# ScalarE's order of casts, copies and sums in the first step of an image pair, in a Winograd convolution

**Trace summary.** The page is one execution under the profiler, slowest core; times in us unless marked ns, Lnnn a source line. Parts: engine busy times, 40 slices in busy tenths (PEclk is TensorE's granted clock), DMA queues, the critical chain, the costliest instruction groups (busy, mean ns, idle before and its releaser), DMA issues.

```text
span 1473.2 us, 49748 instructions
## 1 busy us (share of the span) xinstructions
PE 1398.6 (95%) x21676; PEld 1078.6 (73%) x21676; DVE 1346.2 (91%) x2420; ACT 912.3 (62%) x1538; POOL 146.8 (10%) x133
## 2 busy tenths in 40 slices
PE   1499999999999999999999999999999999999997
PEld 0377777777777777777777777877777777777776
DVE  7989999999989999899999989999999899999994
ACT  6266584856748476674947658385674947658442
POOL 1020020201102020020202002020010202002000
PEclk9999999999999999999999999999999999999999
DMA  6364748557375655838557475755738466474542
GB/s 188 115 160 121 215 122 232 130 169 200 98 237 134 192 150 134 226 98 247 137 172 187 103 221 134 207 145 142 233 85 254 129 179 170 121 221 116 134 112 90
DMA packets 85084, 237.99 MB, mean 162 GB/s; under 512 B 14720, under 2 KB 14848, under 8 KB 78720
## 3 DMA queue, kind: packets, MB, share of 16 engines
q1 hardware_dynamic: 84864, 234.79, 57.3%
HBM read 79.17 MB, written 77.07 MB: 106 GB/s over the span
## 4 chain that ended last, share of the span: by engine, by line
DVE 42%; ACT 20%; PE 14%; DMA 11%; issue 8%; SPq 4%; POOL 0%; ACTq 0%; DVEq 0%; POOLq 0%
PE ps L371 10%; DMA out<-xt 7%; ACT unread L466 6%; DVE va L706 6%; DVE xt L746 6%; DVE diff L671 6%; PE ps L388 4%; DVE vr L706 4%; DMA xt<-x 4%; DVE v L695 4%; ACT unread L450 4%; DVE v L693 3%; DVE v L697 2%; ACT va L519 2%; ACT prod L531 2%
## 5 line engine op out<-in xcount | busy, mean ns | idle before, releaser
L371 PE MATMUL ps<-va,ua 128*64 128x454 f16 (+2 forms) x6930 | 655.0, 334 | 30.1 <-DVE va L706 15.8
L371 PEld LDWEIGHTS ps<-va,ua 128*64 128x64 f16 x6930 | 384.2, 110 | 206.5 <-DVE va L706 16.3
L388 PE MATMUL ps<-va,ua 128*64 128x227 f16 (+1 forms) x6912 | 360.6, 249 | 0.3 <-ACT prod_r L536 0.3
L531 ACT ACTIVATE prod<-ps,unscale 128x336 f32<-128x336 f32 (+1 forms) x384 | 221.6, 581 | 216.5 <-PE ps L371 214.0
L388 PEld LDWEIGHTS ps<-va,ua 128*64 128x64 f16 x6912 | 311.9, 110 | 23.3 <-ACT prod_r L536 0.6
L371 PE MATMUL ps<-st,ur 128*64 128x454 f16 (+2 forms) x2310 | 260.2, 333 | 0.0
L536 ACT ACTIVATE prod_r<-ps,unscale 128x448 f32<-128x448 f32 (+1 forms) x192 | 112.1, 584 | 183.7 <-PE ps L388 183.3
L706 DVE SCALAR_TENSOR_TENSOR va<-v,rstd,va 128x1008 f16<-128x1008 f32 (+1 forms) x128 | 184.2, 1439 | 45.1 <-ACT va L519 45.1
L519 ACT ACTIVATE va<-v,rstd 128x1008 f16<-128x1008 f32 (+1 forms) x128 | 162.8, 1272 | 66.1 <-DVE v L699 66.1
L671 DVE TENSOR_TENSOR diff<-xt 128x896 f32<-128x896 f32 (+1 forms) x192 | 185.5, 966 | 0.3
L746 DVE SCALAR_TENSOR_TENSOR xt<-part,biases,xt 128x1792 f32<-128x1792 f32 (+3 forms) x128 | 183.7, 1435 | 0.1
(11 more groups left out here) (88 smaller groups left out, 1380.5 us busy)
## 6 DMA issues: line engine op xcount, KB each, us to landing
xt<-x SPq DMA_DIRECT2D x32, 1232.0 KB, 9.0
st<-vr SPq DMA_DIRECT2D x192, 171.1 KB, 3.4
out<-xt SPq DMA_DIRECT2D x64, 448.0 KB, 4.9
st<-vr SPq DMA_DIRECT2D x192, 128.4 KB, 3.6
out<-xt SPq DMA_DIRECT2D x64, 336.0 KB, 4.2
xt<-x SPq DMA_DIRECT2D x32, 616.0 KB, 12.6
out<-xt SPq DMA_DIRECT2D x64, 224.0 KB, 2.9
st<-vr SPq DMA_DIRECT2D x64, 171.0 KB, 3.9
```

Of the source, the lines that this page charges most:

```text
L371: mm = nc.tensor.matmul(to(side), lhs[:, side * REST:(side + 1) * REST], rows_, start=(start and i == 0), stop=(i == TERMS - 1), skip_grou ...
L388: mm = nc.tensor.matmul(ps[i * REST:(i + 1) * REST, R_BANK + chain, 0:n * WP - 1], lhs[:, P:CH], rows_, start=(stage == 0 and i_term == 0) ...
L531: nc.scalar.mul(prod[:, stage, slot, 0:2 * n * W].rearrange("p (t c) -> p t c", c=W), ps[:, slot, 0:2 * n * WP].rearrange("p (t c) -> p t ...
```

**Timings so far.**

| quantity | value |
|---|---|
| median of 3 runs | 1477.79 us (1474.38 to 1478.23) |
| profiled execution, its own time | 1474.97 us |
| its span | 1473.2 us |
| TensorE matmul busy | 1398.6 us, 95% of the span |
| VectorE busy | 1346.2 us, 91% |
| ScalarE busy | 912.3 us, 62% |
| granted TensorE clock | 0.999 |

**Task.**

```python
x = x + _L0_conv_ref(_gn(x), L0_conv_weight, L0_conv_bias)
# _gn: g = v.reshape(B, 32, 6, H, W); (g - mean) / sqrt(var + 1e-5)
# _L0_conv_ref: 3x3, padding 1, stride 1, plus bias
```

**Modification.** In step 0 of each pair the cast of image B for the next step stands ahead of the copy of the rest unit's second product (stage 1), where it stood behind it. Also in step 0, the cast of the rest unit for step 2, which opened ScalarE's step 1, stands behind the copy of AB_Y's third product, ahead of image A's sum and of the rest unit's third copy. Steps 1 to 3 keep their order otherwise. No instruction is added or taken away.

```diff
-                        if ahead:
+                        second = (par + (j + 2) // STEPS) % 2, (j + 2) % STEPS
+
+                        def high_rest(to, where):
+
+                            for i in (0, 1):
+                                act.wait_ge(stacked[(to - 1) % 2][i], STACK_INC * ((to - 1) // 2 + 1))
+                            high(to, R, *where)
+
+                        if ahead and j != 1:
                             if jn == 0:
                                 act.wait_ge(rstd_ready, p + 1)
-                            for i in (0, 1):
-                                act.wait_ge(stacked[j % 2][i], STACK_INC * (4 * m + 2 * par + j // 2 + 1))
-                            high(k + 1, R, par_n, jn)
+                            high_rest(k + 1, (par_n, jn))
                         copy_stage(0, k, AB_X, j)
...
                         copy_stage(1, k, AB_Y, j)
+                        if ahead and j == 0:
+                            high(k + 1, B, par_n, jn)
                         copy_stage(1, k, R, j)
-                        if ahead:
+                        if ahead and j:
                             high(k + 1, B, par_n, jn)
...
                         copy_stage(2, k, AB_Y, j)
+                        if j == 0:
+                            high_rest(k + 2, second)
                         if stats == 0:
                             sum_x(p, p_par, A, m + par, 0)
                         copy_stage(2, k, R, j)
```

**Estimate beforehand.** The prediction took TensorE to bound the kernel and only its wait ahead of step 2 to come back, between 11.7 and 17 us, taken as 13: 1477.8 - 13 = 1464.8 us, predicted as 1465 us, range 1457 to 1474.

**Effect.** Change in run time: -1.3%.

| | before | after |
|---|---|---|
| median | 1476.09 us (4 runs, 1473.78 to 1478.23) | 1456.26 us (4 runs, 1456.16 to 1460.11) |
| ratio | | 0.9866, 95% interval 0.985 to 0.9883 |
| profiled execution, its span | | 1456.20 us, 1454.4 us |

What follows compares the result with a forecast made beforehand.

Steps and rivals of the forecast that it cites:

- the term that sized the gain: TensorE's wait ahead of step 2: it alone comes back, 11.7 to 17 us over 15 pairs, taken as 13 us.
- a term was put at nothing: Rest of TensorE's time, outside the wait ahead of step 2: nothing comes back there, since TensorE bounds it.
- what bounds the kernel: Whole kernel: TensorE bounds it, busy for 95% of the span, with 11.7 us of visible loss in 15 waits.
- what the wait ahead of step 2 was: TensorE, 1.12 us in the pair read: it waits for VectorE's low part of image B, though the releaser says issue.
- the two casts give VectorE up to 1.69 + 1.91 = 3.6 us: VectorE's step 0 waits for image B's and the rest unit's casts: up to 3.6 us gained by step 2, 1.12 needed.
- The price: ScalarE: image A's sum and the rest unit's third copy start at most about 1.4 us later; no new wait expected.
- the way to a slower time that the prediction named: Late sum delays the copy past TensorE's need in every pair, trading waits of like size: 1479 us; slower's chance 0.07.

**Why the prediction was right in kind and too small.**

**The main cause.** TensorE bounds the kernel and lost about 1.2 us in each image pair, most of it at the opening of step 2, where it waited for VectorE's low part of image B. VectorE was late because ScalarE kept the rest unit's cast behind a sum of 2.8 us that itself waited for a load. The change puts that cast ahead of the sum, and image B's cast, earlier in the step, into a stretch where ScalarE was idle. The pair fell from 87.73 us in the mean to 86.55 us, and the kernel from 1476.1 to 1456.3 us. It is shown from both sides: the low part ended 0.21 us ahead of TensorE's step in every pair measured before and 1.53 us ahead in the mean after; and with an instruction of some 3 us put ahead of that low part in the changed kernel, the distance was 0.2 us again in the mean and TensorE lost 1.55 us per pair at that place.

**What failed: the term that sized the gain.** The prediction held that only TensorE's wait ahead of step 2 comes back, and put it at 13 us: between 11.7 us, the total of TensorE's listed waits there, and 17 us, 15 times one pair's 1.12 us. In the traces 18.9 us came back. The step 2 openings gave 14.6 us of it, more than the listed 11.7, since the list leaves out some 0.2 us of each wait. And a term was put at nothing without a reason: 3.8 us, 0.25 us in each of 15 pairs, at step 2's third stage, where TensorE waited for a copy of ScalarE's. That copy runs late when VectorE does: with VectorE alone held up in the changed kernel 0.2 us per pair of this wait came back in the mean, though ScalarE's program was the same. The list shows no wait for that copy, since the modelled ends of the matmuls cover it; the distance from the copy's end to the matmul, 0.05 us in every pair, shows it. The last 0.5 us came back in step 1 of the first pair.

**Right: what bounds the kernel, and what the wait ahead of step 2 was.** The profile gave its releaser as issue; reading it as the end of VectorE's low part was borne out, by the 0.21 us in every pair and by the instruction put ahead of that low part.

**Half right: that the two casts give VectorE up to 1.69 + 1.91 = 3.6 us.** Both waits went. But VectorE, now earlier, has to wait 1.17 us until TensorE has finished AB_Y's third product and ScalarE has copied it, so by step 2 its low part was 2.2 us earlier (19.16 us after the start of step 1 before, 16.94 us after). That was enough, as the prediction had it: only 0.9 us was wanted for TensorE.

**Not seen: that the two moves do not add.** Image B's cast alone gave nothing (1477.5 us against 1475.8 us of before in the same comparison): between 100 and 1400 us VectorE waited 25.4 us less for image B's cast, but 14.6 us for the copy of AB_Y's third product and 11.9 us more for the rest unit's cast. The rest unit's cast alone made the kernel slower, 1486.0 us: TensorE waited 1.9 us in nearly every pair at the small product of the next pair's means, because ScalarE's sums ended 0.95 us later and GpSimd's four tiny instructions behind them took 9.6 us in the pair read, where they took 7.0 us after the whole change. Before, their data were out 0.47 us ahead of TensorE; with this cast moved, step 2 opens 0.9 us earlier in the mean. With that product moved one place later and nothing else, the same kernel took 1457.1 us. So the gain is the rest unit's cast's; image B's earlier cast is what lets it run early without holding up the sums, and has no gain of its own.

**The price.** That the later sum and copy would make TensorE wait, the way to a slower time that the prediction named, did not come about in the whole change: in the pair read both begin 0.4 us later against the start of step 1, and TensorE waits for neither. Where it did come about, in the rest unit's cast alone, it came through GpSimd, which the prediction did not look at.

**Where the 19.8 us come from.** With the order of before and only the sum's wait for its load taken away, the kernel took 1464.7 us: 11.1 us. The rest, 8.7 us, needs the rest unit's cast ahead of the sum.

**What to carry to other kernels.**

When an engine that executes in order hands small results to a busy engine, put them ahead of whatever may wait for a load, and fill idle time with them. Size the gain by the time from one product to the next, set against an equal product that waits for nothing, and not by the list of waits alone: here that gives losses of 0.90 and 0.23 us a pair, where the list had 0.78 in all. Comparing whole rounds of the kernel before would not have done, since its shortest pair, of 87.18 us, still held 0.63 us of the loss. And before one link of such a chain is moved, look at every consumer behind it, the tiny ones on another engine too; a move that is good in company can be a loss alone.

**What the runs showed of the hardware.**

**GpSimd's tiny instructions wait on VectorE's stream.** The four instructions on 4 elements per partition take 0.19 to 0.20 us each while VectorE is idle (the second group of the same four in each pair) and up to 3.98 us, in the kernels before and after, while it is busy without a gap. The Trainium skill's page "SBUF — State Buffer", section "Who interferes with whom", says that a VectorE instruction with two SBUF inputs contends with a GpSimd instruction that reads SBUF; the trace agrees. The page has the shared ports held for the whole of one instruction, which it says of VectorE's two-port modes; here a GpSimd instruction of 3.97 us spanned seven of VectorE's. In the kernel before, all 60 such delayed instructions ended within 0.07 us after the end of a VectorE instruction, and the one that followed there always took a scalar for each partition from a tile. That such an instruction is what lets GpSimd in was not tested; in the changed kernel 2 of 56 delayed ones, and with the rest unit's cast alone 3 of 58, ended where another kind followed.

**TensorE's clock can fall after a wait of about 2 us.** In the changed kernel with VectorE held up, TensorE waited 1.37 us at the opening of step 2 and, one product later, 2.56 us for GpSimd; the first of these stretches is that second wait, and the others follow it (window: us, busy and matmuls, granted clock, DMA share, GB/s):

```profile
735.40:738.10 2.70, 0.16 (x2) 0.97 0.00 0
738.10:739.50 1.40, 1.38 (x12) 0.50 0.00 0
739.50:741.00 1.50, 1.50 (x12) 0.50 0.41 92
741.00:742.50 1.50, 1.50 (x16) 0.89 0.90 199
742.50:744.00 1.50, 1.50 (x34) 1.00 0.93 212
```

The granted clock fell to 0.50, the lower of its two levels (1.2 GHz in place of 2.4), for about 3 us, and the product took 4.21 us where it takes 2.74 us. With the rest unit's cast alone, of twelve waits of 1.9 us for GpSimd in the inner 13 pairs three were followed by such a slow product (4.30 to 4.41 us; in the first of them the granted clock was 0.50 from 551.5 to 553.0 us) and nine were not (2.74 us); why only some are was not tried.
